# Six of eight column regions read a second time, three buffers for their blocks, rings of three

**Profiler page.** One profiled execution on the slowest core, in us unless ns is written; L12 is line 12 of the kernel. 1 busy time (PEld: TensorE's weight loads), 2 busy tenths in 40 slices (PEclk: granted clock), 3 DMA queues, 4 the chain that ended last, 5 costly groups with the idle time before them and its releaser, 6 DMA issues.

```text
span 1702.3 us, 27861 instructions
## 1 busy us (share of the span) xinstructions
PE 1647.5 (97%) x7936; PEld 1404.7 (83%) x7936; DVE 1332.6 (78%) x2362; ACT 1290.2 (76%) x4152; POOL 1317.8 (77%) x1094
## 2 busy tenths in 40 slices
PE   4889999999999999999999999999999999999997
PEld 3667888888888888888888888888888888888876
DVE  6998777787777877777787878777787777877775
ACT  4777877777777777777777778777777777777663
POOL 3667888888788787888878788787878878787774
PEclk9999999999999999999999999999999999999998
DMA  9999999999899989999898999989899998999983
GB/s 286 302 299 288 317 275 280 280 289 297 252 310 266 292 261 297 294 272 289 264 305 266 289 291 265 289 272 290 282 276 302 269 285 271 290 288 270 291 253 106
DMA packets 361691, 474.94 MB, mean 279 GB/s; under 512 B 29249, under 2 KB 218945, under 8 KB 361537
## 3 DMA queue, kind: packets, MB, share of 16 engines
q1 hardware_dynamic: 343680, 456.76, 89.4%
q10 hardware_dynamic: 17856, 16.39, 3.2%
HBM read 456.52 MB, written 16.52 MB: 278 GB/s over the span
## 4 chain that ended last, share of the span: by engine, by line
PE 90%; DVE 4%; issue 2%; ACTq 1%; ACT 1%; SPq 1%; POOL 1%; DMA 0%; DVEq 0%
PE out L531 13%; PE out L533 13%; PE out L532 13%; PE col_t L446 9%; PE out2b L509 7%; PE out2b L515 7%; PE out2b L512 7%; PE out2a L509 7%; PE out2a L515 6%; PE out2a L512 6%; DVE acc L740 2%; ACTq L580 1%; PE proj L460 1%; DVE col_t L858 1%; PE proj L475 1%
## 5 line engine op out<-in xcount | busy, mean ns | idle before, releaser
L413 POOL TENSOR_TENSOR row_lo<-quad_nat,row_hi 128x512 fp32r<-128x512 f32 x640 | 817.4, 1302 | 233.3 <-ACT row_hi L634 232.9
L874 DVE TENSOR_TENSOR col_lo<-col_t,col_hi 128x512 fp32r<-128x512 f32 x1024 | 698.8, 682 | 349.9 <-ACT col_hi L644 347.9
L644 ACT ACTIVATE col_hi<-col_t 128x512 fp32r<-128x512 f32 x1024 | 608.1, 594 | 345.2 <-PE col_t L446 316.8
L413 POOL TENSOR_TENSOR row_lo<-plain_nat,row_hi 128x512 fp32r<-128x512 f32 x384 | 492.2, 1303 | 136.3 <-ACT row_hi L634 136.3
L531 PE MATMUL out<-col_hi,h_hi 128*128 128x512 f32 x1024 | 437.9, 428 | 27.6 <-DVE col_lo L874 23.5
L858 DVE STREAM_TRANSPOSE col_t<-squares 128x512 f32<-128x512 f32 x640 | 456.1, 713 | 5.9 <-DMA squares<-in_adj 5.9
L446 PE MATMUL col_t<-ident,plain_nat 128*128 128x128 f32 x1536 | 418.1, 273 | 9.6 <-DMA plain_nat<-in_adj 9.6
L634 ACT ACTIVATE row_hi<-quad_nat 128x512 fp32r<-128x512 f32 x640 | 400.9, 626 | 24.7 <-PE out2a L515 10.2
L533 PE MATMUL out<-col_hi,h_lo 128*128 128x512 f32 x1024 | 406.3, 397 | 0.0
L532 PE MATMUL out<-col_lo,h_hi 128*128 128x512 f32 x1024 | 400.3, 391 | 0.0
L446 PEld LDWEIGHTS col_t<-ident,plain_nat 128*128 128x128 f32 x1536 | 305.5, 199 | 24.1 <-issue 9.5
(11 more groups left out here) (68 smaller groups left out, 1292.9 us busy)
## 6 DMA issues: line engine op xcount, KB each, us to landing
squares<-in_adj SPq DMA_DIRECT2D x1280, 128.0 KB, 4.3
quad_nat<-in_adj SPq DMA_DIRECT2D x160, 1024.0 KB, 6.9
plain_nat<-in_adj SPq DMA_DIRECT2D x96, 1024.0 KB, 8.4
rows<-in_x ACTq DMA_DIRECT2D x16, 256.0 KB, 3.5
hp_hi<-h_hi_rows SPq DMA_DIRECT2D x15, 256.0 KB, 3.5
hp_lo<-h_lo_rows SPq DMA_DIRECT2D x15, 256.0 KB, 4.4
y_rows<-rows ACTq DMA_DIRECT2D x15, 256.0 KB, 4.2
acc<-in_x SPq DMA_DIRECT2D x40, 64.0 KB, 4.9
```

What stands on the lines that cost most here:

```text
L413: nc.gpsimd.tensor_tensor(row_lo[:, k % RING, :], row_tile(k), row_hi[:, k % RING, :].bitcast(F32), ALU.subtract).then_inc(row_lo_done, 1)
L644: nc.scalar.activation(col_hi[:, slot, :], col_t[k % RING][:, :], ACT.Copy, accum_out=colsum[:, t, half:half + 1]).then_inc(col_hi_done, 1)
L874: nc.vector.tensor_tensor(col_lo[:, slot, :], col_t[k % RING][:, :], col_hi[:, slot, :].bitcast(F32), ALU.subtract).then_inc(col_lo_done, 1)
```

**Timings so far.**

| | before |
|---|---|
| median of three runs | 1710.88 us |
| profiled execution | 1704.13 us, span 1702.3 us |
| PE busy | 1647.5 us (97%), 7936 matmuls and transposes |
| DVE, ACT, POOL busy | 1332.6, 1290.2, 1317.8 us (78%, 76%, 77%) |
| DMA | 474.94 MB, mean 279 GB/s over the span |
| the loads' queue waits for quad blocks to be split | 460.5 us in 111 waits |
| the loads' queue waits for a region to be transposed | 257.8 us in 61 waits |
| PE waits for a plain block to be loaded | 9.6 us, once |
| chain that ended last | PE 90% of the span, DVE 4% |

**Task.**

```python
# x: (8192, 128) float32, adj: (8192, 8192) float32
def layer(X, A, W_in, W_out):
    def message(X, A, W):
        deg = jnp.sum(A, axis=1, keepdims=True)
        return A / jnp.where(deg > 0, deg, 1.0) @ X @ W
    return message(X, A, W_in) + message(X, A.T, W_out)

h = jnp.maximum(layernorm(x), 0.0)
out = x + layer(h, adj, W_in, W_out)
```

**Modification.** Region 4 moves from the plain to the quad regions: two of eight regions are transposed by TensorE, and six are read a second time and transposed by VectorE (16 plain and 48 quad units a panel, 24 and 40 before). The quad blocks get three buffers, and the rings of split halves and of PSUM banks for column tiles go from four to three; a spare bank takes the last panel's projection. The loads stay on SyncE's queue as they were, with a sixth region after block 13.

```diff
--- before.py
+++ after.py
@@ -55,12 +55,13 @@
     WINDOW = 2 * Q
     WINDOWS = UNITS // WINDOW
     BUFS = 2
-    RING = 4
+    QUAD_BUFS = 3
+    RING = 3
     AHEAD = 2
     LAST = PANELS - 1
     X_GROUPS = [(0, 2), (2, 4), (4, 6), (6, 8), (8, 12), (12, BLOCKS)]
-    PLAIN_REGIONS, QUAD_REGIONS = (0, 4, 7), (1, 2, 3, 5, 6)
-    REGION_AFTER = {0: 0, 2: 1, 5: 2, 8: 3, 11: 4}
+    PLAIN_REGIONS, QUAD_REGIONS = (0, 7), (1, 2, 3, 4, 5, 6)
+    REGION_AFTER = {0: 0, 2: 1, 5: 2, 8: 3, 10: 4, 13: 5}
     REGION = 2 * BW
     SPAN = REGION // Q
     REGION_TILES = REGION // P
@@ -98,9 +99,9 @@
     EARLY = list(FINISHED_IN.values())
     TAIL = [c for c in CHUNKS if c not in EARLY and c != KEPT]
     FINISH_ORDER = EARLY + TAIL + [KEPT]
-    assert D == P and PANELS == BLOCKS and UNITS % RING == 0 and PLAINS % BUFS == 0 and QUADS % BUFS == 0
+    assert D == P and PANELS == BLOCKS and PLAINS % BUFS == 0 and QUADS % QUAD_BUFS == 0
     assert CHUNKS[0] == ("plain", 0) and PLAIN_REGIONS[0] == 0 and PLAIN_REGIONS[-1] == N // REGION - 1
-    assert len(TAIL) <= RING - 1
+    assert len(TAIL) <= RING
 
     adj_panels = adj.rearrange("(n p q) j -> n p q j", p=P, q=Q)
     adj_squares = adj.rearrange("(n b r q) j -> n r q b j", b=Q, r=S, q=Q)
@@ -162,7 +163,7 @@
 
 
         plain_nat = sb("plain_nat", [P, BUFS, Q, BW])
-        quad_nat = sb("quad_nat", [P, BUFS, Q, BW])
+        quad_nat = sb("quad_nat", [P, QUAD_BUFS, Q, BW])
         squares = sb("squares", [P, BUFS, BW // S, SPAN])
         row_hi = sb("row_hi", [P, RING, BW], F32R)
         row_lo = sb("row_lo", [P, RING, BW], F32R)
@@ -179,6 +180,7 @@
 
 
         col_t = [pb(f"col_t{n}") for n in range(RING)]
+        spare = pb("spare")
         out2 = [pb("out2a"), pb("out2b")]
         out1 = pb("out1")
         proj = pb("proj")
@@ -196,7 +198,7 @@
         x_loaded = [sem(f"x_loaded{g}") for g in range(len(X_GROUPS))]
         w_loaded = sem("w_loaded")
         plain_loaded = [sem("plain_loaded0"), sem("plain_loaded1")]
-        quad_loaded = [sem("quad_loaded0"), sem("quad_loaded1")]
+        quad_loaded = [sem(f"quad_loaded{n}") for n in range(QUAD_BUFS)]
         squares_loaded = [sem("squares_loaded0"), sem("squares_loaded1")]
         rows_loaded = sem("rows_loaded")
         y_stored = sem("y_stored")
@@ -248,13 +250,15 @@
 
         def block_buffer(chunk):
 
-            return (plain_nat if plain(chunk) else quad_nat)[:, chunk[1] % BUFS]
+            return plain_nat[:, chunk[1] % BUFS] if plain(chunk) else quad_nat[:, chunk[1] % QUAD_BUFS]
 
         def block_loaded(eng, p, chunk):
 
-            per_panel = (PLAINS if plain(chunk) else QUADS) // BUFS
-            loaded = (plain_loaded if plain(chunk) else quad_loaded)[chunk[1] % BUFS]
-            eng.wait_ge(loaded, 16 * (per_panel * p + chunk[1] // BUFS + 1))
+            kind, i = chunk
+            if plain(chunk):
+                eng.wait_ge(plain_loaded[i % BUFS], 16 * (PLAINS // BUFS * p + i // BUFS + 1))
+            else:
+                eng.wait_ge(quad_loaded[i % QUAD_BUFS], 16 * (QUADS // QUAD_BUFS * p + i // QUAD_BUFS + 1))
 
         def row_tile(k):
 
@@ -354,9 +358,9 @@
                     loaded = plain_loaded[i % BUFS]
                 else:
 
-                    before = ROW_SLOT["quad", (i - BUFS) % QUADS] + (0 if i >= BUFS else -BLOCKS)
+                    before = ROW_SLOT["quad", (i - QUAD_BUFS) % QUADS] + (0 if i >= QUAD_BUFS else -BLOCKS)
                     wait(sp, row_lo_done, UNITS * p + Q * before + Q)
-                    loaded = quad_loaded[i % BUFS]
+                    loaded = quad_loaded[i % QUAD_BUFS]
                 first_col = BW * block_of(chunk)
                 sp.dma_start(block_buffer(chunk), adj_panels[p][:, :, first_col:first_col + BW]).then_inc(loaded, 16)
 
@@ -410,7 +414,7 @@
                 for k in range(UNITS):
 
                     pool.wait_ge(row_hi_done, UNITS * p + k + 1)
-                    nc.gpsimd.tensor_tensor(row_lo[:, k % RING, :], row_tile(k), row_hi[:, k % RING, :].bitcast(F32),
+                    nc.gpsimd.tensor_tensor(row_lo[:, (UNITS * p + k) % RING, :], row_tile(k), row_hi[:, (UNITS * p + k) % RING, :].bitcast(F32),
                                             ALU.subtract).then_inc(row_lo_done, 1)
                     if p == LAST and k % Q == 0 and k // Q in FINISHED_IN:
                         column_degrees(FINISHED_IN[k // Q])
@@ -439,11 +443,11 @@
 
         @block.tensor
         def _(pe):
-            def transpose(k, t):
+            def transpose(p, k, t):
 
                 (_, i), tile = col_chunk(k)
                 source = plain_nat[:, i % BUFS, t, :].rearrange("p (k c) -> p c k", c=Q)
-                return nc.tensor.transpose(col_t[k % RING][:, P * t:P * t + P], source[:, tile, :], ident[:, :])
+                return nc.tensor.transpose(col_t[(UNITS * p + k) % RING][:, P * t:P * t + P], source[:, tile, :], ident[:, :])
 
             def wait_transpose(p, k):
 
@@ -481,7 +485,7 @@
                 buf = p % 2
                 for k in range(UNITS):
                     unit = UNITS * p + k
-                    b, q, slot = k // Q, k % Q, k % RING
+                    b, q, slot = k // Q, k % Q, unit % RING
                     if k == Q and not first:
                         project_panel(p - 1)
                     if q == 0 and last and b in FINISHED_IN:
@@ -490,7 +494,7 @@
                     transposes = ahead % UNITS in PLAIN_UNITS and not (last and ahead >= UNITS)
                     if transposes:
                         wait_transpose(*((p, ahead) if ahead < UNITS else (p + 1, ahead - UNITS)))
-                        transpose(ahead % UNITS, 0)
+                        transpose(p + ahead // UNITS, ahead % UNITS, 0)
 
                     pe.wait_ge(row_lo_done, unit + 1)
                     if k == 0 and not first:
@@ -508,14 +512,14 @@
                     o2 = out2[b % 2][:, :]
                     nc.tensor.matmul(o2, hi, row_hi[:, slot, :], start=q == 0, stop=False)
                     if transposes:
-                        transpose(ahead % UNITS, 1)
+                        transpose(p + ahead // UNITS, ahead % UNITS, 1)
                     nc.tensor.matmul(o2, hi, row_lo[:, slot, :], start=False, stop=False)
                     if transposes:
-                        transpose(ahead % UNITS, 2)
+                        transpose(p + ahead // UNITS, ahead % UNITS, 2)
                     nc.tensor.matmul(o2, lo, row_hi[:, slot, :], start=False,
                                      stop=q == Q - 1).then_inc(row_used, 1)
                     if transposes:
-                        transpose(ahead % UNITS, 3).then_inc(transposed, 1)
+                        transpose(p + ahead // UNITS, ahead % UNITS, 3).then_inc(transposed, 1)
 
                     pe.wait_ge(col_lo_done, unit + 1)
                     if k == 0:
@@ -537,15 +541,15 @@
             pe.wait_ge(w_loaded, 32)
             wait_transpose(0, 0)
             for t in range(Q - 1):
-                transpose(0, t)
-            transpose(0, Q - 1).then_inc(transposed, 1)
+                transpose(0, 0, t)
+            transpose(0, 0, Q - 1).then_inc(transposed, 1)
             multiply_units(0)
             for p in range(1, LAST):
                 multiply_units(p)
             multiply_units(LAST, last=True)
             for n, chunk in enumerate(TAIL):
                 project_chunk(chunk, col_t[n])
-            project_panel(LAST, col_t[RING - 1])
+            project_panel(LAST, spare)
             project_chunk(KEPT)
 
 
@@ -641,7 +645,7 @@
                     wait(act, col_used, unit - RING + 1)
                     chunk, tile = col_chunk(k)
                     t = Q * CHUNKS.index(chunk) + tile
-                    nc.scalar.activation(col_hi[:, slot, :], col_t[k % RING][:, :], ACT.Copy,
+                    nc.scalar.activation(col_hi[:, slot, :], col_t[slot][:, :], ACT.Copy,
                                          accum_out=colsum[:, t, half:half + 1]).then_inc(col_hi_done, 1)
                     if first:
                         j, kk = k // WINDOW, k % WINDOW
@@ -855,23 +859,23 @@
                 slot, t = turn % BUFS, d % REGION_TILES
                 if t == 0:
                     dve.wait_ge(squares_loaded[slot], 16 * Q * Q * (turn // BUFS + 1))
-                nc.vector.transpose(col_t[k % RING][:, :].rearrange("p (i s) -> p i s", s=S),
+                nc.vector.transpose(col_t[(UNITS * p + k) % RING][:, :].rearrange("p (i s) -> p i s", s=S),
                                     squares[:, slot, :, S * t:S * t + S]).then_inc(col_t_done, 1)
 
             def split_units(p, half, last=False):
                 first = first_panel(p)
                 for k in range(UNITS):
                     unit = UNITS * p + k
-                    b, q, slot = k // Q, k % Q, k % RING
+                    b, q, slot = k // Q, k % Q, unit % RING
                     if k + 1 in QUAD_UNITS:
 
```

(8 more changed lines are left out.)

**After the run.** Change in run time: +8.3%.

The changed kernel takes 1852.74 us, the median of four runs (1843.14 to 1859.0), against 1711.18 us before in the same comparison: a ratio of 1.0826 with a 95% interval of 1.0769 to 1.0883. It is 142 us slower, and the forecast was 35 us faster.

What follows compares the result with a forecast made beforehand. The prediction took TensorE to bound the kernel, with loads nearly the second limit: 1711 us - 59 (fewer transposes) + 19 (gaps in loads) + 5 (first panel) = 1676 us, range 1648 to 1724 us.

Steps and rivals of the forecast that it cites:

- TensorE sets the pace before: In steady panels TensorE is busy without a gap; fewer transposes cut 100.0 us a panel to 96.3 us, 59 us in all.
- The step that failed: In each panel's loads, a sixth region makes 93 us of 96; gaps still lose 1.2 us a panel, 19 us in all.
- A third buffer makes the gaps shorter: In the loads of quad blocks, a third buffer shortens gaps; 1.2 us a panel is still lost, 19 us in all.
- The first panel was counted at 5 us: The first panel, also loading x and h's halves, has little room for 2.1 MB more: 5 us added.
- DVE is off the path and rings of three cost nothing: In four units DVE needs 5.5 us against TensorE's 6.0 us; rings of three leave enough time, so nothing was counted.
- The strongest way to the other side: Loads gated by buffers keep 282 GB/s: 107 us a panel, about 1815 us; any slower outcome was given 0.14.

**Why the prediction was wrong.**

The main cause of the measured outcome: with the sixth region, 2.1 MB more in each panel, the loads of adj that SyncE issues on one queue became the limit, at 110.5 us a panel where the kernel before took 100.8 us. Fourteen panel intervals of 9.7 us more, 10.5 us in the first panel and 5.5 us in the last make 152 us, the difference of the two profiled spans (1702.3 and 1855.1 us) but for 1 us. With the sixth region alone put into the kernel before, it took 1850.93 us, as much as the whole change. The same loads in the same order with nothing computed took 109 us a panel, and with the quad blocks moved to ScalarE's queue the changed kernel took 1767.9 us in place of 1852.7 us.

- TensorE sets the pace before, and 512 fewer transposes would take 59 us from it. The first half was right: TensorE was 97% busy and 90% of the chain, and the 100.0 us a panel worked out from two of its units measured 100.8 us. The 59 us were never reached, since the limit had moved to the loads; no run here shows a panel of the changed kernel that only TensorE bounds. Its busy time didn't even fall, 1658.2 us after 1647.5 us; its mean granted clock did, from 0.994 to 0.962 of 2.4 GHz.
- The step that failed: a panel's loads were put at 93 us, by adding the time of blocks at 399 GB/s to that of regions at 267 GB/s and 4 us for the rest, and what TensorE then loses in gaps at 1.2 us a panel. Blocks and regions are 89 of these 93 us; in their place the same loads took 109 us with nothing computed. Each rate was about right for its kind alone (387 and 271 GB/s there), and the sum was 7 us short of the 96.3 us that a panel took at first. But the mix on one queue didn't stay there. A load raises its semaphore sixteen times, once as each of its parts lands. At first the sixteen parts of a block landed within 1 us or so; by the third panel the sixteenth came some 5 us behind the other fifteen, the first and the last lay over 6 us apart, the issue of a region's 16 transfers had grown from 12.6 to 16.0 us, and a panel took 108.9 us. In the kernel, one added wait a panel in which all loads land brought the time from 1852.7 to 1809.2 us and the region's issue behind it back to 8.2 us.
- A third buffer makes the gaps shorter, and this was counted as help. Together with the shorter rings it took SyncE's waits for quad blocks from 635.6 us (six regions, two buffers) to 95.4 us, and the time stayed the same, 1850.9 and 1852.7 us. One loss was changed for another: with two buffers the queue often stands in a wait and the DMA engines run empty, with three it hardly ever does and one part of each block falls behind the others. For the three buffers the added wait supports this, and it gave back 43 of 142 us; for the two, the waits are the evidence, and no run tested them by themselves.
- The first panel was counted at 5 us and lost 10.5 us: the term was half of what it measured, of little weight in 142 us.
- DVE is off the path and rings of three cost nothing. Nothing in the runs speaks against either. With the rings alone, at five regions, the ratio was 1.0008 (0.9998 to 1.0017); DVE's transpose took 710 ns as before, and what DVE lost was waiting for regions, 213.2 us.
- The strongest way to the other side was loads that are gated by buffers and keep only the overall rate of before, 282 GB/s and 107 us a panel, with 1815 us. That is nearly the rate that came, 275 GB/s and 110.5 us a panel, but not its mechanism: in the changed kernel the waits of SyncE's queue for buffers of quad blocks and regions fell from 718 to 175 us, and its issues grew from 829 to 1602 us. As far as the changed kernel goes, the nearness is luck; with two buffers, where the queue did wait, the rate was 278 GB/s. The 718 us of waits before were read as room. That the DMA engines also caught up with each other in them is likely, as they do so in the added wait, but no run shows it.

What stays open: with two queues 57 us of the loss remain, 14 us of it in the first panel; DVE still waits 143.7 us for regions, and whether a third buffer for regions would take them was not tried. Why one part of each block falls behind in the mix, and not with blocks alone, and whether it is always the same DMA engine's, no record here tells. Nor was it tested whether the late part holds up the queue or is itself a sign of what does: the added wait both empties the queue and lets the late part catch up.

**What to carry to other kernels.**

Rates read from stretches with one kind of transfer in flight need not add when the kinds share one in-order queue: before spending the slack of such a queue, run its loads alone in their real order for several panels, and see whether the rate holds. A queue that waits for buffers 42% of its time (718 of 1702 us here) need not be 42% free. Where an issue takes longer while the DMA's share falls, look at how far apart the landings of one transfer lie, and whether it is one that is late; then try a second issuing queue, which gave 85 us here, where a third buffer for blocks gave nothing.

**What the runs showed of the hardware.**

With all computing left out, a full queue of mixed loads slowed by itself from 314 to 267 GB/s within 200 us, and on another range of rows from 319 to 266 GB/s; blocks alone held 387 GB/s and regions alone 271 GB/s for the whole of their phases. In the slowed stretches fifteen of a block's sixteen parts landed within 1.4 us, and the last over 5 us later. Two queues gave 327 GB/s with the same two kinds mixed, for as long as blocks were left:

```profile
200.00:400.00 200.00, 0.00 (x0) 1.00 0.94 266
...
1300.00:1500.00 200.00, 0.00 (x0) 1.00 1.07 327
```

These are two windows without computing, the first with all loads on one queue, the second with the quad blocks on ScalarE's (us, POOL busy, PEclk, DMA share, GB/s). The Trainium skill, "DMA: Bandwidth & Descriptors", section "Issuing engines are not separate DMA queues", says that issuing from several engines saves only the sequencer's issue time, which is usually small. The measurement differs, and decides here: issuing was no small time here, 1602 of 1855 us in the changed kernel, and the second queue took 85 us from the kernel's 1852.7 us. With nothing computed a panel took 98 us against 109 us, though blocks ran ahead of the kernel's order there.

The 16 transfers of 128 KB that go to quarters of the partitions in turn moved a region at 271 GB/s; the same region as 4 transfers of 512 KB, each to one quarter of the partitions, moved at 222 GB/s. Fewer and larger transfers were slower.
